# Second attention block of a four-block transformer kernel: keys and values from one product, layer norm on ScalarE, a pipeline of seven steps

## Chip, cores and metric

The kernel runs on one core of a Trainium2 chip. A core has TensorE (PE in the profile), VectorE (DVE), ScalarE (ACT), GpSimd (POOL) and SyncE (SP, which only issues transfers here). The metric is the time of one execution on the device in microseconds (us). Everything is float32.

## What is computed

Sixteen sequences of 128 tokens with 256 features pass through four residual blocks. The change is in the third one, a gated attention in its linear form:

```python
a = layernorm(x)                      # audio
Q = elu(a @ Wq.T + bq) + 1
K = elu(ctx @ Wk.T + bk) + 1
V = ctx @ Wv.T + bv
KV = einsum('btd,bte->bde', K, V);  K_sum = K.sum(axis=1)
o = (Q @ KV) / (Q * K_sum + 1e-6)     # elementwise quotient
o = o @ Wo.T + bo
x = x + tanh(g) * (layernorm(a + o) * gamma + beta)
```

The first block is a softmax attention, the second a product-key mixture of experts with a dense layer beside it, the fourth a routed feed-forward layer with eight experts of which each token takes one. In the code `elu(z) + 1` is written as `min(exp(z), 1) + relu(z)`.

## The kernel before

A tile is one sequence: 128 tokens on the 128 partitions, 256 features along the free side, so there are T = 16 tiles. Each block is a software pipeline over the tiles. The engines run separate instruction streams; semaphores (`c["kv"]`, `c["xn"]`, ...) tie them together, and each engine works strictly in its own written order. `pipeline` calls a step function with the step number t, its parity q and the list `live` of stages that have a tile in this step; stage k of step t works on tile t - k. The first steps are unrolled, the middle ones lie in a loop of two steps per pass, and the last ones (the drain) are unrolled again.

- `step_a`, `step_b`, `step_c` are the first, second and third block. `step_b` and `step_c` overlap at their border: with `LAG_C = 1`, step 0 of block c stands behind step 17 of block b on every engine, step 1 behind 18, and step 2 behind 19, the last of block b.
- In `step_c` the work on a tile is: statistics of x (L721 to L342 by `ln_stats`: bn_stats L338, bn_aggr L340, the epsilon L342), 1/sqrt on GpSimd (`ln_rstd`, L351), normalising on VectorE (`ln_apply`, L346), two transposes on TensorE (L1085) and a copy by ScalarE (L1008), the Q product (L1257), its exp and relu on ScalarE (L1023, L1025) and the sum of both on VectorE (L711). The context tile `ctxb` is loaded by SyncE (L386); TensorE makes K in one bank, starting it with a product of a row of ones by the bias row (L1275) and adding the context product (L1277), and V in another bank (L1279). ScalarE takes exp and relu of K from the bank (L1034, L1035), VectorE joins them (L706) and adds the bias to V (L757).
- K^T V with the sum of K as column 257 is L1288, its copy L1042, Q (KV) L1298. The denominator is L717, its reciprocal L736, the quotient L742, the output product L1266, the residual L768, its statistics L752 to L763; GpSimd turns statistics into a scale and a shift by `scale_and_shift` (L473, L474, L477); ScalarE normalises (L1000); GpSimd multiplies by gamma, adds beta and adds to x (L493, L495, L497). Statistics of the new x (L721, L731, L733), scale and shift, normalising on ScalarE (L1048), transposes, copy (L1014), the gate product (L1307) and its bias (L773) prepare the fourth block. GpSimd also adds the output bias to the normalised input (`audio`, L500).
- SyncE in `load_c`: step t loads the context of tile t (from tile 2 on only once the K and V products of tile t - 2 are done), then two pieces of 512 KB of the fourth block's weights (L392; the first of them waits for the last x of block b, L698), then stores the finished x of tile t - 7 (L397).
- There are eight steps' worth of stages in block c (stage 7 is the gate product), so 23 steps. `kept_dots` holds banks 4 and 5, `table_dots` banks 2 and 3.
- Behind block c, VectorE and TensorE compute the routing (L783 on), and from about 517 us `step_f` does the fourth block in 23 slots.

The order of block c on TensorE, the engine's full step before, is: gate transposes, input transposes, Q product, output product, K, V, K^T V, Q (KV), gate product.

## Time and profile before

| | us |
|---|---|
| three runs: lowest, median, highest | 702.73, 705.43, 706.0 |
| the profiled execution, its own time | 705.3 |
| its span | 703.6 |
| block c's matmuls until the routing begins | 360.9 to 496.2 |
| mean granted TensorE clock | 0.955 |

The span runs from the first to the last instruction of the profiled execution; 1.7 us of its own time lie around it. In the profile a group is a source line with an engine and a tile name; "busy" is the sum of its bars. The bars of neighbouring instructions of one engine overlap by some hundredths of a microsecond, so the distance of two starts is what an instruction costs its engine. A float32 matmul appears as two records (a transpose as one). The chain of waits is followed back from the end of the execution: each piece is either work or what released it. "Clock" is the granted clock of TensorE as a share of 2.4 GHz.

### The profile page before, as it was taken

What the parts mean: (1) busy time and instruction counts of PE and PEld (TensorE: products, weight loads), DVE (VectorE), ACT (ScalarE), POOL (GpSimd) and SP (SyncE); (2) the same over time, 40 slices, a digit from 0 to 9 for tenths busy, and PEclk for the clock granted to TensorE, in tenths of its full rate; (3) what the DMA queues carried; (4) which work ended last, traced back from release to release, by engine and by line L of the source; (5) the groups of instructions that cost most, each with busy time, mean ns of one, the idle gap of its engine ahead of it and who ended that gap; (6) DMA issues with size and microseconds to landing.
All of it is one profiled execution on the core that took longest, in us unless ns stands there. A gap on an engine that the chain in (4) does not pass through costs nothing.

```text
span 703.6 us, 13259 instructions
## 1 busy us (share of the span) xinstructions
PE 631.4 (90%) x3588; PEld 524.7 (75%) x3589; DVE 528.4 (75%) x1387; ACT 319.9 (45%) x686; POOL 446.1 (63%) x460
## 2 busy tenths in 40 slices
PE   5799679999999999999889999995449999999993
PEld 5787446777777777776678888884448999999992
DVE  3587999999999999999836898986734545455441
ACT  2344455666666666665434555553012323323230
POOL 2111677999999999999752676767025565656551
PEclk9999889999999999999999999997559999999998
DMA  6623000000000000000007656540101111211110
GB/s 217 238 84 112 1 0 1 1 1 1 0 0 0 0 0 0 0 0 1 0 1 262 210 161 210 162 148 30 63 15 49 47 62 45 58 44 48 55 37 8
DMA packets 19729, 41.73 MB, mean 59 GB/s; under 512 B 4014, under 2 KB 12207, under 8 KB 19057
## 3 DMA queue, kind: packets, MB, share of 16 engines
q1 hardware_dynamic: 14400, 26.24, 11.5%
q0 software_dynamic: 3312, 8.13, 4.0%
q10 hardware_dynamic: 1984, 6.98, 2.8%
q8 instruction: 14, 0.23, 0.1%
q14 instruction: 19, 0.15, 0.1%
HBM read 37.14 MB, written 5.11 MB: 60 GB/s over the span
## 4 chain that ended last, share of the span: by engine, by line
PE 47%; DVE 26%; issue 16%; DMA 6%; POOL 2%; ACT 1%; DVEq 1%; SPq 0%; POOLq 0%; ACTq 0%
PE bank L1359 9%; DVE kept_dots L600 8%; DVE region L605 5%; PE table_dots L1345 5%; DMA region<-tokens,index_in 4%; PE kept_dots L1345 4%; PE table_dots L1203 3%; PE bank L1085 2%; PE kept_dots L1277 2%; PE bank L1137 2%; PE kept_dots L1279 2%; PE table_dots L1288 2%; PE bank L1257 2%; PE bank L1298 2%; PE bank L1266 2%
## 5 line engine op out<-in xcount | busy, mean ns | idle before, releaser
L436 POOL TENSOR_TENSOR region<-region 128x1024 f32<-128x1024 f32 x64 | 124.6, 1960 | 13.0 <-PE bank L1163 13.0
L351 POOL TENSOR_TENSOR rstd<-ve,neg_half 128x1 f32<-128x1 f32 x55 | 30.5, 554 | 100.4 <-DVE ve L342 100.3
L444 POOL TENSOR_TENSOR region<-region 128x1088 f32<-128x1088 f32 x32 | 82.1, 2567 | 11.4 <-ACT region L943 11.4
L943 ACT ACTIVATE region<-region,rz 128x1088 f32<-128x1088 f32 x64 | 76.5, 1199 | 19.3 <-DVE region L605 12.1
L1359 PE MATMUL bank<-region 128*128 x368 | 83.4, 380 | 0.8 <-DVE region L861 0.8
L600 DVE SCALAR_TENSOR_TENSOR kept_dots<-region,table_dots 128x1024 f32<-128x1024 f32 x64 | 81.6, 1275 | 1.7 <-issue 1.5
L1154 PEld LDWEIGHTS bank<-xT,region 128*128 128x128 f32 x512 | 65.1, 201 | 19.6 <-issue 9.5
L605 DVE TENSOR_TENSOR region<-kept_dots,region 128x1024 f32<-128x1024 f32 x64 | 77.3, 1208 | 0.0
L1154 PE MATMUL bank<-xT,region 128*128 128x128 f32 x512 | 66.1, 285 | 10.6 <-ACT region L949 7.4
L1359 PEld LDWEIGHTS bank<-region 128*128 128x128 f32 x368 | 68.1, 190 | 9.5 <-issue 1.2
L515 POOL DMA_INDIRECT region<-tokens,index_in x23 | 34.8, 1512 | 60.4 <-DVE region L871 38.2
L1071 ACT ACTIVATE region<-table_dots,region 128x128 f32<-128x128 f32 x96 | 27.4, 369 | 84.7 <-PE table_dots L1345 84.7
L1203 PE MATMUL table_dots<-region,xT 128*128 128x512 f32 x128 | 60.7, 618 | 5.1 <-DVE kept_dots L600 3.8
L1146 PE MATMUL bank<-region 128*128 128x256 f32 x256 | 61.9, 385 | 2.1 <-DVE xs L698 2.1
L1170 PE MATMUL bank<-region 128*128 128x256 f32 x256 | 57.9, 379 | 0.0
L1146 PEld LDWEIGHTS bank<-region 128*128 128x128 f32 x256 | 47.2, 194 | 8.0 <-DVE xs L698 2.7
L1170 PEld LDWEIGHTS bank<-region 128*128 128x128 f32 x256 | 47.4, 190 | 5.8
L955 ACT ACTIVATE region<-bank 128x512 f32<-128x512 f32 x32 | 19.1, 596 | 68.8 <-PE bank L1163 68.8
L1071 ACT ACTIVATE region<-kept_dots,region 128x128 f32<-128x128 f32 x88 | 25.2, 369 | 52.3 <-PE kept_dots L1345 52.3
L1203 PEld LDWEIGHTS table_dots<-region,xT 128*128 128x128 f32 x128 | 23.6, 195 | 32.6 <-issue 23.9
L1345 PEld LDWEIGHTS table_dots<-xT,region 128*128 128x128 f32 x384 | 46.0, 197 | 2.4 <-DVE xT L881 1.8
L1345 PE MATMUL table_dots<-xT,region 128*128 128x128 f32 x384 | 46.3, 280 | 1.4 <-DVE xT L881 1.4
(198 smaller groups left out, 1382.1 us busy)
## 6 DMA issues: line engine op xcount, KB each, us to landing
region<-in_w SPq DMA_DIRECT2D x32, 512.0 KB, 4.8
ctxb<-in_ctxT SPq DMA_DIRECT2D x32, 128.0 KB, 2.1
xs<-in_x SPq DMA_DIRECT2D x16, 128.0 KB, 2.1
tokens<-xs SPq DMA_DIRECT2D x16, 128.0 KB, 4.5
region<-in_demb ACTq DMA_DIRECT2D x1, 1024.0 KB, 4.9
region<-in_wup ACTq DMA_DIRECT2D x1, 1024.0 KB, 4.8
region<-in_wdn ACTq DMA_DIRECT2D x1, 1024.0 KB, 5.6
region<-in_uemb ACTq DMA_DIRECT2D x1, 1024.0 KB, 4.9
```

What stands on the lines that cost most here:

```text
L436: pool.tensor_tensor(score[:, r, h, 0:HID].rearrange("p (a b) -> p a b", b=NK), simE[:, r, h, 0:NX].unsqueeze(2).to_broadcast([P, NX, NK]) ...
L444: pool.tensor_tensor(score[:, q, h + 1], score[:, q, h], score[:, q, h + 1], ALU.add)\
L600: dve.scalar_tensor_tensor(out=kept_dots[:, :], in0=score[:, r, h, 0:HID], scalar=top[:, r, h, TOP - 1:TOP], in1=table_dots[:, :], op0=ALU ...
L605: dve.tensor_tensor(score[:, r, h, 0:HID], kept_dots[:, :], score[:, r, h, 0:HID], ALU.mult)\
L943: act.activation(score[:, q, h], score[:, q, h], ACT.Silu, scale=rz[:, q, h:h + 1])\
L1071: last = act.activation(hTd[:, r, m * P:(m + 1) * P], banks[2 + 2 * r + g][:, (m % 4) * P:(m % 4 + 1) * P], ACT.Relu, bias=b1s[:, bass.ds( ...
L1146: last = pe.matmul(y_b, hT[:, r, m * P:(m + 1) * P], wdns[:, m], start=(m == 0), stop=False)
L1154: last = pe.matmul(up_b[:, m * P:(m + 1) * P], wups[:, k, (4 * g + m) * P:(4 * g + m + 1) * P], xT[:, q, k], start=(k == 0), stop=(k == KC ...
L1170: last = pe.matmul(y_b, pickT[:, q, m * P:(m + 1) * P], uembs[:, m], start=False, stop=(m == IC - 1))
L1203: last = pe.matmul(banks[2 + g], xT[:, q, k], dembs[:, k, g * BANK:(g + 1) * BANK], start=(k == 0), stop=(k == KC - 1))
L1345: last = pe.matmul(banks[2 + 2 * r + g][:, m * P:(m + 1) * P], w1_slot[r][:, k, (4 * g + m) * P:(4 * g + m + 1) * P], xT[:, r, k], start=( ...
L1359: last = pe.matmul(banks[6][:, 0:D], hTd[:, q, m * P:(m + 1) * P], w2s[:, bass.ds(e, 1), m].rearrange("p a n -> p (a n)"), start=(m == 0), ...
```

## The change

- The K and V products become one product of 512 columns (L1254 of the changed file) into bank 1, without the bias product. VectorE adds both biases with one instruction of 512 elements (L767) into `kv_c`, which takes the place of `v_c` and `k1`. ScalarE takes exp of the K half of `kv_c` and then, after a wait for that (`kx`), relu in place (L1016, L1018).
- The input layer norm is applied by ScalarE as x * scale + shift (L1050) in place of VectorE; GpSimd therefore makes a shift as well (three instructions in place of one).
- K and V of tile t are made in step t in place of t + 1, and the later stages are renumbered: seven stages, 22 steps. Every engine's order inside the step is new, statistics and their follow-ups on VectorE are spread between other work, and the banks are assigned anew (Q product bank 4, Q (KV) bank 5, input transposes bank 6, gate transposes and gate product bank 0).
- SyncE's code is as before. The K and V semaphore that its context loads wait for now fires in step t.

The core of the diff (initial waits of the unrolled steps and the removed lines of the old order are cut):

```diff
-        v_c, at3 = carve(region3, at3, 2, D + 1)
-        k1, at3 = carve(region3, at3, 2, D)
+        kv_c, at3 = carve(region3, at3, 2, 2 * D + 1)
...
+        r_bkv = rowb[:, D:3 * D]
...
             def step_c(t, q, live):
+                if 1 in live:
+                    pool.wait_ge(c["xn"], t)
+                    pool.tensor_tensor(audio[:, tile_of(t - 1)].rearrange("p a d -> p (a d)"), xn[:, 1 - q], r_bo, ALU.add)\
+                        .then_inc(c["ab"], 1)
+                if 5 in live:
...
+                    scale_and_shift(rstd3[:, r:r + 1], shift3[:, r:r + 1], ve3[:, r:r + 1], mv3[:, r, 0:1],
+                                    d["rstd"], d["shift"], s)
                 if 0 in live:
...
-                    ln_rstd(pool, q, t, c["ve"], c["rstd"])
...
+                    pool.wait_ge(c["ve"], t + 1)
+                    scale_and_shift(rstd[:, q:q + 1], shift[:, q:q + 1], ve[:, q:q + 1], mv[:, q, 0:1],
+                                    c["rstd"], c["shift"], t)
+                if 4 in live:
...
                     pool.wait_ge(c["n"], s + 1)
...
+                    pool.tensor_tensor(x_at(s), x_at(s), res[:, q], ALU.add).then_inc(c["x"], 1)
+                if 3 in live:
...
+                    scale_and_shift(rstd2[:, r:r + 1], shift2[:, r:r + 1], ve2[:, r:r + 1], mv2[:, r, 0:1],
+                                    c["rstd2"], c["shift2"], s)
...
+                if 1 in live:
+                    s, r = t - 1, 1 - q
+                    dve.wait_ge(c["kex"], s + 1)
+                    dve.scalar_tensor_tensor(out=kv_c[:, r, 0:D], in0=kexp[:, r], scalar=1.0, in1=kv_c[:, r, 0:D],
+                                             op0=ALU.min, op1=ALU.add).then_inc(c["k1"], 1)
...
+                if 0 in live:
+                    dve.wait_ge(c["kv"], t + 1)
+                    wait(dve, c["kvm"], t - 1)
+                    dve.tensor_tensor(kv_c[:, q, 0:2 * D], banks[1][:], r_bkv, ALU.add).then_inc(c["vb"], 1)
...
+                if 4 in live:
+                    s = t - 4
+                    dve.wait_ge(c["x"], s + 1)
+                    dve.bn_stats(stats3[:, q, :], x_at(s)).then_inc(ln3_bn, 1)
+                if 1 in live:
+                    s, r = t - 1, 1 - q
+                    dve.wait_ge(c["qex"], s + 1)
+                    dve.scalar_tensor_tensor(out=q1T[:, r], in0=qexp, scalar=1.0, in1=q1T[:, r],
+                                             op0=ALU.min, op1=ALU.add).then_inc(c["q1"], 1)
...
+                if 1 in live:
+                    s, r = t - 1, 1 - q
+                    act.wait_ge(c["vb"], s + 1)
+                    wait(act, c["k1"], s - 1)
+                    act.activation(kexp[:, r], kv_c[:, r, 0:D], ACT.Exp).then_inc(c["kx"], 1)
+                    act.wait_ge(c["kx"], s + 1)
+                    act.activation(kv_c[:, r, 0:D], kv_c[:, r, 0:D], ACT.Relu).then_inc(c["kex"], 1)
...
+                if 0 in live:
...
+                    held(act, c["shift"], 2 * t + 2)
+                    wait(act, c["xT"], t - 1)
+                    wait(act, c["ab"], t - 1)
+                    act.activation(xn[:, q], x_at(t), ACT.Identity, bias=shift[:, q:q + 1],
+                                   scale=rstd[:, q:q + 1]).then_inc(c["xn"], 1)
...
+                if 0 in live:
...
+                    pe.wait_ge(ld_cc[q], loads(t, q))
+                    wait(pe, c["vb"], t)
                     for k in range(KC):
...
+                        last = pe.matmul(banks[1][:], ctxb[:, q, k], wkvs[:, k], start=(k == 0), stop=(k == KC - 1))
                     last.then_inc(c["kv"], 1)
...
-                    pe.matmul(banks[4][:, 0:D], ones[0:1, :], r_bk[0:1], start=True, stop=False)
...
+                if 0 in live:
...
+                    pe.wait_ge(c["xn"], t + 1)
+                    wait(pe, c["xTs"], t)
+                    transpose2(banks[6], xn[:, q], c["xT"])
...
-            pipeline(pe, T, 5, step_a, then=(5, step_b, LAG_B, (8, step_c, LAG_C, None)))
+            pipeline(pe, T, 5, step_a, then=(5, step_b, LAG_B, (7, step_c, LAG_C, None)))
```

The order of the changed ScalarE step: exp and relu of K (t - 1), normalising of the residual (t - 4) and of the new x (t - 6), copy of the input transposes (t - 1), copy of the gate transposes (t - 6), the input layer norm (t), exp and relu of Q (t - 1), the two copies of K^T V (t - 1). That of GpSimd: audio (t - 1), scale and shift of the new x (t - 5), of the input (t), gamma, beta and x (t - 4), scale and shift of the residual (t - 3).

**TensorE, the border of block b and block c.** L1146, L1163 and L1170 (L1166, L1183, L1190 in the changed file) are block b's dense product, transposes and expert product. Before, from the expert product of block b's step 18 to the first product of its step 19, with step 1 of block c between them:

```order
L1170 MATMUL bank7<-region1 128x256 x8
L1085 MATMUL bank1<-ident,xn 128x128 x2
L1275 MATMUL kept_dots<-rowb,ones 128x256
L1277 MATMUL kept_dots<-region4,ctxb 128x256 x2
L1279 MATMUL kept_dots<-region4,ctxb 128x256 x2
L1146 MATMUL bank7<-region1 128x256 x4
```

And now:

```order
L1190 MATMUL bank7<-region1 128x256 x8
L1254 MATMUL bank1<-region4,ctxb 128x512 x2
L1284 MATMUL kept_dots<-xT,region4 128x128 x4
L1290 MATMUL table_dots<-region3 128x257 x2
L1105 MATMUL bank6<-ident,xn 128x128 x2
L1166 MATMUL bank7<-region1 128x256 x4
```

Between the last two steps of block b, block c now has the 512-column product, the Q product and K^T V of tile 0, and the transposes of tile 1, which come last before block b's next product.

**TensorE, one full step of block c.** Before:

```order
L1085 MATMUL bank1<-ident,region3 128x128 x2
L1085 MATMUL bank1<-ident,xn 128x128 x2
L1257 MATMUL bank0<-xT,region4 128x128 x4
L1266 MATMUL bank7<-region4,region3 128x256 x2
L1275 MATMUL kept_dots<-rowb,ones 128x256
L1277 MATMUL kept_dots<-region4,ctxb 128x256 x2
L1279 MATMUL kept_dots<-region4,ctxb 128x256 x2
L1288 MATMUL table_dots<-region3 128x257 x2
L1298 MATMUL bank6<-region3 128x128 x4
L1307 MATMUL bank7<-wgates,region2 128x8 x2
```

Now:

```order
L1254 MATMUL bank1<-region4,ctxb 128x512 x2
L1263 MATMUL kept_dots<-region3 128x128 x4
L1105 MATMUL bank0<-ident,region3 128x128 x2
L1284 MATMUL kept_dots<-xT,region4 128x128 x4
L1290 MATMUL table_dots<-region3 128x257 x2
L1297 MATMUL bank0<-wgates,region2 128x8 x2
L1105 MATMUL bank6<-ident,xn 128x128 x2
L1312 MATMUL bank7<-region4,region3 128x256 x2
```

The three products L1275, L1277 and L1279 are one, L1254, at the head of the step; the input transposes moved from near the head to near the end.

**VectorE, the end of a full step of block c.** Before (L346 is the layer norm, L757 the bias of V):

```order
L742 TENSOR_TENSOR region3<-bank7,region3 128x256
L346 TENSOR_SCALAR xn<-xs,mv,rstd 128x256
L752 BN_STATS stats2<-region3 128x6
L757 TENSOR_TENSOR region3<-kept_dots,rowb 128x256
L761 BN_AGGR mv2<-stats2 128x2
L763 TENSOR_SCALAR ve2<-mv2 128x1
L768 TENSOR_TENSOR region3<-bank6,region3 128x256
L773 TENSOR_TENSOR logits<-bank7,rowb 128x8
```

Now (L767 adds both biases, L775 takes the statistics of the new x, L779 joins exp and relu of Q):

```order
L758 TENSOR_TENSOR region3<-kept_dots,region3 128x256
L763 BN_AGGR mv2<-stats2 128x2
L767 TENSOR_TENSOR region3<-bank1,rowb 128x512
L771 TENSOR_SCALAR ve2<-mv2 128x1
L775 BN_STATS stats3<-xs 128x6
L779 SCALAR_TENSOR_TENSOR region3<-region2,region3 128x256
L784 TENSOR_TENSOR logits<-bank0,rowb 128x8
L789 BN_AGGR mv3<-stats3 128x2
```

The layer norm is gone from VectorE, the bias addition has twice the width, and the statistics of the new x (tile t - 4), which wait for GpSimd in the same step, stand ahead of the joining of Q.

## Rows read from the trace of the kernel before

**Rows 1.** Windows view: us, PE, PEld, DVE, ACT, POOL busy (instructions), clock, DMA share, GB/s

```profile
440.00:460.00 20.00, 20.00 (x123) 17.05 (x122) 18.77 (x54) 10.56 (x32) 14.87 (x33) 1.00 0.58 180
```

**Rows 2.** Chain of waits, K and V in one full step: start us, us, what

```profile
424.51 0.62 PE kept_dots L1275 x2
425.13 1.06 PE kept_dots L1277 x4
426.20 0.86 PE kept_dots L1279 x4
```

**Rows 3.** Chain of waits, first and last tiles of block c (L1275 begins K)

```profile
372.75 4.46 DMA ctxb<-in_ctxT
377.25 0.69 PE kept_dots L1275 x2
...
403.31 0.62 PE kept_dots L1275 x2
...
466.99 0.62 PE kept_dots L1275 x2
...
496.19 18.00 issue
```

**Rows 4.** Timeline, 512-column products in block b: start us, us, engine, line, what

```profile
302.58 0.19 PEld L1203 LDWEIGHTS table_dots<-region,xT 128*128 128x128 f32 x1 [0.24 <-issue]
...
303.01 0.19 PEld L1203 LDWEIGHTS table_dots<-region,xT 128*128 128x128 f32 x1 [0.24 <-issue]
```

**Rows 5.** VectorE groups, 405 to 465 us: busy, mean ns, idle before

```profile
L736 DVE RECIPROCAL region<-region 128x256 f32<-128x256 f32 x9 | 15.8, 1753 | 0.0
L346 DVE TENSOR_SCALAR xn<-xs,mv,rstd 128x256 f32 x8 | 6.2, 770 | 0.0
L717 DVE TENSOR_SCALAR region<-region 128x128 f32<-128x128 f32 x16 | 3.9, 285 | 0.7
L706 DVE SCALAR_TENSOR_TENSOR region<-region 128x256 f32<-128x256 f32 x9 | 3.9, 430 | 1.1 <-issue 1.1
...
L757 DVE TENSOR_TENSOR region<-kept_dots,rowb 128x256 f32<-128x256 f32 x9 | 3.6, 403 | 0.0
```

**Rows 6.** VectorE group in block b, 512 elements from a bank, 200 to 300 us

```profile
L671 DVE TENSOR_TENSOR region<-bank,max_b 128x512 f32<-128x512 f32 x6 | 4.1, 676 | 0.0
```

**Rows 7.** GpSimd groups, 405 to 465 us (a power; the audio addition)

```profile
L473 POOL TENSOR_TENSOR rstd<-ve,neg_half 128x1 f32<-128x1 f32 x18 | 10.7, 595 | 0.0
...
L500 POOL TENSOR_TENSOR region<-xn,rowb 128x256 f32 x8 | 5.8, 728 | 0.0
```

**Rows 8.** Timeline, the layer norm beside an idle GpSimd

```profile
386.06 0.40 DVE L346 TENSOR_SCALAR xn<-xs,mv,rstd 128x256 f32<-128x256 f32 x1
```

**Rows 9.** Timeline, the layer norm beside a busy GpSimd

```profile
427.60 0.64 POOL L495 TENSOR_TENSOR region<-region,rowb 128x256 f32<-128x256 f32 x1
427.62 0.77 DVE L346 TENSOR_SCALAR xn<-xs,mv,rstd 128x256 f32 x1
```

**Rows 10.** Timeline, border of block b and block c

```profile
351.64 0.55 POOL L351 TENSOR_TENSOR rstd<-ve,neg_half 128x1 f32<-128x1 f32 x1 [0.49 <-DVE ve L342]
...
356.61 0.65 PE L1163 MATMUL bank<-ident,region 128*128 128x128 f32 x4 [1.76 <-DVE region L660]
...
360.38 2.48 POOL L468 TENSOR_TENSOR region<-region 128x1088 f32<-128x1088 f32 x1
...
363.32 1.89 PE L1146 MATMUL bank<-region 128*128 128x256 f32 x8
...
371.31 0.48 DVE L698 SCALAR_TENSOR_TENSOR xs<-bank,gate,xs 128x256 f32<-128x256 f32 x1 [6.78 <-PE bank L1170]
```

**Rows 11.** ScalarE group, 405 to 465 us: a layer norm of 256 elements

```profile
L1048 ACT ACTIVATE region<-xs,shift,rstd 128x256 f32 x8 | 4.8, 601 | 0.0
```

**Rows 12.** Windows view, the clock in the drain of block c (columns of rows 1)

```profile
478.00:482.00 4.00, 2.26 (x17) 1.81 (x15) 3.61 (x10) 1.47 (x3) 2.81 (x7) 1.00 0.09 29
482.00:486.00 4.00, 2.75 (x10) 1.90 (x10) 2.34 (x10) 1.47 (x3) 3.42 (x10) 0.69 0.10 33
```

More of the change, by code:

```diff
@@ L1268, in step_c @@
[L1268 to L1280 removed]
+                if 0 in live:
+                    if isinstance(t, int) and t == 0:
+                        pe.wait_ge(ld_cw, 48)
+                        pe.wait_ge(b["ex"], T)
+                    pe.wait_ge(ld_cc[q], loads(t, q))
+                    wait(pe, c["vb"], t)
+                    for k in range(KC):
+                        last = pe.matmul(banks[1][:], ctxb[:, q, k], wkvs[:, k], start=(k == 0), stop=(k == KC - 1))
@@ L1283, in step_c @@
                     s = t - 2
-                    pe.wait_ge(c["k1"], s + 1)
-                    pe.wait_ge(c["vb"], s + 1)
-                    wait(pe, c["kvms"], s)
-                    for k in range(KC):
-                        last = pe.matmul(banks[2 + k][:, 0:D + 1], k1[:, q, k * P:(k + 1) * P], v_c[:, q],
-                                         start=True, stop=True)
-                    last.then_inc(c["kvm"], 1)
-                if 3 in live:
-                    s, r = t - 3, 1 - q
                     pe.wait_ge(c["kvms"], s + 1)
@@ new lines, in step_c @@
+                if 1 in live:
+                    s, r = t - 1, 1 - q
+                    if isinstance(t, int) and t == 1:
+                        pe.wait_ge(b["zz"], HEADS * T)
+                        pe.wait_ge(b["pick"], HEADS * T)
+                        pe.wait_ge(b["tailz"], T)
+                        pe.wait_ge(c["ones"], 1)
+                    pe.wait_ge(c["xTs"], s + 1)
+                    wait(pe, c["qex"], s)
+                    for o in range(KC):
+                        for k in range(KC):
+                            last = pe.matmul(banks[4][:, o * P:(o + 1) * P], wqcs[:, k, o * P:(o + 1) * P], xT[:, r, k],
+                                             start=(k == 0), stop=(k == KC - 1))
+                    last.then_inc(c["qT"], 1)
+                    pe.wait_ge(c["k1"], s + 1)
+                    wait(pe, c["kvms"], s)
+                    for k in range(KC):
+                        last = pe.matmul(banks[2 + k][:, 0:D + 1], kv_c[:, r, k * P:(k + 1) * P], kv_c[:, r, D:2 * D + 1],
+                                         start=True, stop=True)
+                    last.then_inc(c["kvm"], 1)
@@ L1303, in step_c @@
+                if 6 in live:
+                    s = t - 6
                     pe.wait_ge(d["xTs"], s + 1)
-                    wait(pe, d["lgs"], s)
-                    wait(pe, c["r"], at_most(t - 3, T))
                     for k in range(KC):
-                        last = pe.matmul(banks[7][:, D:D + E], xT3[:, k], wgates[:, k], start=(k == 0), stop=(k == KC - 1))
+                        last = pe.matmul(banks[0][:, D:D + E], xT3[:, k], wgates[:, k], start=(k == 0), stop=(k == KC - 1))
@@ L1308, in step_c @@
                     last.then_inc(d["lg"], 1)
-            pipeline(pe, T, 5, step_a, then=(5, step_b, LAG_B, (8, step_c, LAG_C, None)))
+                if 0 in live:
+                    if isinstance(t, int) and t == 0:
+                        pe.wait_ge(b["act2"], 2 * T)
+                    pe.wait_ge(c["xn"], t + 1)
+                    wait(pe, c["xTs"], t)
+                    transpose2(banks[6], xn[:, q], c["xT"])
+                if 2 in live:
+                    s = t - 2
+                    if isinstance(t, int) and t == 2:
+                        pe.wait_ge(b["x"], T)
+                    pe.wait_ge(c["ao"], s + 1)
+                    wait(pe, c["r"], s)
+                    for k in range(KC):
+                        last = pe.matmul(banks[7][:, 0:D], den[:, q, k], wocs[:, k], start=(k == 0), stop=(k == KC - 1))
+                    last.then_inc(c["oo"], 1)
```

241 lines of the change are left out of this document (85 added, 156 removed).

## Prediction, made before the changed kernel ran

> **What bounds the kernel now.** I read the page first, then the windows view for stretches of the third block (block c), then the chain of waits, and at last the timeline at the block's two ends. The span is 703.6 us; the profiled execution took 705.3 us, so 1.7 us lie around the span, and it stands 0.1 us below the median of 705.43. In the stretch of full steps TensorE is busy for all of 20 us, VectorE for 18.77, GpSimd for 14.87 and ScalarE for 10.56 [rows 1]. A modelled matmul bar alone proves little, but the chain runs through TensorE from one matmul to the next there. Block c has four parts [rows 3]. The first K product that waits is that of tile 2: its context was issued at 372.75, took 4.46 us, and the product starts at 377.25. Four tiles later (403.31) the steps are full. The next nine take 63.68 us, 7.08 each. The last K (tile 15) starts at 466.99, and the routing begins at 496.19, 29.2 us later. The four light steps, without the gate's stages, take 26.06 us. The sum below has one term for each part; blocks a, b and d are untouched, and their orders are the same.
>
> **A full step on TensorE.** Removed: the bias product, 0.62 us, the K product, 1.06, and the V product, 0.86, together 2.54 [rows 2]. Added: two float32 matmuls of 512 columns, four passes of 0.43 (the distance of two starts [rows 4]), 1.72. The other products keep their shapes. That is 7.08 - 0.82 = 6.26 us if TensorE stays the bound. The gain is not from the width: eight passes of half the width cost the same. It is the bias product and the 0.2 us that the pass behind it loses (1.06 against 0.86).
>
> **Does something else stop it at more than 6.26?** VectorE's 18.77 of 20 us are 6.64 of its 7.08. It loses the layer norm, 0.77 [rows 5], and its bias addition grows from 0.40 [rows 5] to 0.68, the price of 512 elements read from a bank [rows 6]: 6.64 - 0.77 + 0.28 = 6.15. The waits of bn_aggr for its own bn_stats now lie behind other work. GpSimd's 14.87 of 20 are 5.26 a step; two small instructions of about 0.2 join for the input's shift: 5.7. ScalarE's 10.56 are 3.7 a step; with the layer norm it is 4.3, and relu now waits for exp. So three engines lie within a tenth of each other, and the hand-overs count. The closest one is VectorE's statistics of the new x (tile t - 4). They wait for GpSimd's last wide operation of the same step. GpSimd gets there after two groups of scale and shift, each a power of 0.60 [rows 7] and two small ones, and three wide operations of 0.64 [rows 9]: about 3.9 us after VectorE's epsilon for tile t - 5, which ends 0.9 into the step. So the statistics can start near 5.0, and the distance of starts puts them near 4.9 on VectorE itself. A tenth is lost, and the step ends near 6.0 to 6.2. I take **6.35** for the full step: TensorE's 6.26 and a little jitter. The bounds are 6.26 and 6.9 (the first rival).
>
> **One cost of the two together.** In the fill, with GpSimd idle, the layer norm took 0.40 us [rows 8]; in the full step it started beside a wide GpSimd operation and took 0.77, ending 0.15 after that operation [rows 9]. So VectorE's 256-element scalar operations already wait for GpSimd, and the change removes the longest of these waits. Left are the two joins of exp and relu and the denominators [rows 5], and each may meet a GpSimd bar.
> The Trainium skill (SBUF — State Buffer, section SBUF: two separate sides) calls the port pair that VectorE and GpSimd share an exclusive lock, held for the whole instruction, by a VectorE operation with two SBUF inputs or in a two-port mode. By that rule the joins and the denominators exclude all of GpSimd's bars; rows 9 agree for the layer norm. What it would give is the first rival.
>
> **Light steps.** The same 0.82 comes off: 26.06 holds one step of 7.08, so the other three are 6.33 each; four steps at 5.5 are 22.0. VectorE and GpSimd have less to do there.
>
> **The border with block b.** Here the new order costs. Between TensorE's steps 18 and 19 of block b stood the transposes of tile 0 and its K and V (2.8 us). Now there stand the 512-column product (1.72), the Q product, K^T V and the transposes of tile 1. Those need the input norm of tile 1, so GpSimd's scale and shift. GpSimd reaches them only after block b's last sum, which runs from 360.38 to 362.86 [rows 10], then the audio addition (0.73 [rows 7]) and the group (0.95): 364.6. ScalarE's layer norm (0.60, as L1048 [rows 11]) and semaphores follow: the transposes run near 365.4. TensorE's step 19 of block b starts near 365.7, where it started at 363.32 [rows 10]: **+2.4 us**. Everything behind it follows: x of tile 15 (371.31 [rows 10]), the weight loads that wait for it, the context of tile 2 queued behind them, so 377.25 becomes 379.65. One step earlier there is a smaller wait of the same kind. Epsilon is done at about 351.5 [rows 10], scale and shift at 352.65, the norm at 353.3, and only then can TensorE begin step 18, 2.9 us later than now. Of that it has 1.8 us of idle (it waits up to 356.61 for VectorE [rows 10]); the last 1.0 is inside the 365.7, covered by GpSimd's lateness. Bounds: 0 and +3.
>
> **The clock.** Before, TensorE had tile 1's work to do while the context of tile 2 was on its way. Now the product of tile 2 stands first in step 2, so TensorE is idle from 373.5 to 379.65, some 6 us. In the drain the clock fell after a stretch in which TensorE was busy for 2.26 of 4 us (1.00, then 0.69 [rows 12]). I expect a short fall to the lower level, 1.2 GHz, from which the light steps start. If it does not fall, the cost is 0; if it stays low for as long as the idle lasted, 6 us at half rate lose 3.0. I take **+1.5**.
> The Trainium skill (TensorE: Matmul & The Clock Gate, section Part 1: The HAM clock gate (the "warmup" mystery)) says that an idle array falls to half rate and busy matmuls release it. By it the term is above nothing; this case's trace has the fall, not this gap.
>
> **The drain.** 29.2 us from the last K to the routing. Counted by the same hand-overs for the new order: the join of K near +7.0, K^T V 9.2, its copy 10.5, denominators 11.0, reciprocal (1.75 [rows 5]) 13.2, quotient 14.0, output product and its statistics 16.6; GpSimd, still with tile 14, is free at 18.1, scale and shift 19.0, norm 19.7, gamma to x 21.8, statistics 22.8, the last scale and shift 23.8, norm 24.4, transposes, copy, gate at the low clock 27. I take **27.2**, -2.0; bounds 25.5 and 29.2.
>
> **The sum** against 705.3: border +2.4; clock +1.5; light steps 22.0 - 26.06 = -4.06; full steps 9 x (6.35 - 7.08) = -6.57; drain -2.0. Together -8.7: **696.6 us**, 1.3% below the median.
>
> **Rivals.**
> 1. The VectorE-GpSimd pair becomes the bound. GpSimd's 5.7 and VectorE's joins and denominators (2 x 0.43 + 2 x 0.285 = 1.43 [rows 5]) exclude each other: 7.1, less some 0.2 of overlapping starts, 6.9 a step. For it: 0.77 against 0.40. Against: only the 0.15 us after the release was not hidden there. Time: 696.6 + 9 x 0.55 = 701.6.
> 2. Slower, by one ring. VectorE's statistics of x, join of Q, logits, aggregate, then the next step's statistics, denominators and epsilon (2.3 us by bars), and GpSimd's two groups and three wide operations (3.8), with hand-overs 0.3: 6.4. If also K's join holds GpSimd (0.43), Q's join waits for a power (0.6) and the denominators for the audio addition (0.73), the ring is 8.1 us and the time 696.6 + 9 x 1.75 = 712. It decides for slower from 7.75 a step (709.2). Against it: GpSimd's idle hides some, and three full collisions every step are many.
> 3. The change saves no step time because the wide product, alone in bank 1, waits for its own evacuation: VectorE adds the biases near the end of its step (about 4.8 us in), and TensorE comes back after 6.3. Slack 1.5. If VectorE runs 2 us behind, a step is near 7.0: 702.5.
>
> **Chances.** Forecast 0.60 (its own range 693 to 699.5). Rival 1: 0.20, about half of it below 701.9. Rival 2: 0.08. Rival 3 with a longer low clock or a larger border: 0.12, a third of it below 701.9 and a little above 709. A measurement of this kernel tells about 0.5% from no change, so 701.9 to 709.0 is "the same". Faster 0.60 + 0.10 + 0.05 = 0.75; slower 0.09; same 0.16. Range: down to 692.5 (full step 6.26, drain 25.5, clock 0), up to 703.5, past rival 1 with its low clock.
>
> **What would show it.** TensorE idle some 6 us ahead of tile 2's product, and the clock below 1.00 there; four light steps of 5.5 and nine full ones near 6.35 between starts of L1254, with the chain on TensorE; the last x of block b near 373.7; 27 us from the last L1254 to the routing. VectorE or GpSimd in the chain of the full steps, or joins (L744, L779) with a mean well above 0.43, would be rival 1 or 2. I am wrong if full steps stay above 6.9, or if TensorE's step 19 of block b starts where it did.

## The result, and the profile after

| | before | changed |
|---|---|---|
| median | 705.5 us | 702.74 us |
| profiled execution | 705.3 us | 702.77 us |
| its span | 703.6 us | 701.1 us |

The ratio is 0.9966, with a 95% interval of 0.995 to 0.9983: faster by 0.34%, 2.4 us, where 8.7 were forecast. The gain is real by its interval, but under the 0.5% that the prediction counted as faster. The time itself lies in the stated range of 692.5 to 703.5, near its upper end.

Each part of block c is read from its own two rows. Below are the starts of the K/V product of tiles 2, 6 and 15 from TensorE's timeline, and from the chain of waits the row at which the routing begins. They answer to [rows 3].

```profile
378.50 3.78 PE L1254 MATMUL bank<-region,ctxb 128*128 128x512 f32 x4 [5.96 <-DMA ctxb<-in_ctxT]
...
402.90 1.45 PE L1254 MATMUL bank<-region,ctxb 128*128 128x512 f32 x3
...
461.30 1.02 PE L1254 MATMUL bank<-region,ctxb 128*128 128x512 f32 x2
```

```profile
491.40 0.00 DVE region L807
```

The table counts from block b's x of tile 13. Before (its row now stands under "The border" below):

```profile
350.15 0.48 DVE L698 SCALAR_TENSOR_TENSOR xs<-bank,gate,xs 128x256 f32<-128x256 f32 x1 [2.27 <-PE bank L1170]
```

| part of block c | before | now | difference | forecast |
|---|---|---|---|---|
| x of tile 13 to K/V of tile 2 | 27.10 | 29.61 | +2.51 | +2.4 |
| four light steps, with the low clock | 26.06 | 24.40 | -1.66 | -2.56 (clock +1.5, steps -4.06) |
| nine full steps | 63.68 | 58.40 | -5.28 | -6.57 |
| drain | 29.2 | 30.1 | +0.9 | -2.0 |
| sum | 146.04 | 142.52 | -3.52 | -8.73 |

The light-step difference holds one slow step: 8.04 from product to product, where the next three take 5.45. In that step the K/V product and the Q (KV) product behind it run at the low clock (3.58 and 1.62 us by their starts, against 1.72 and 0.89). So the clock costs 2.6 here and the four steps alone would be 21.8. Outside block c the profiled execution is 1.0 us longer.

**The gap and the clock.** Windows view (columns as [rows 1]):

```profile
372.50:376.50 4.00, 0.05 (x1) 0.00 (x0) 3.44 (x8) 0.60 (x1) 1.30 (x4) 1.00 0.56 170
376.50:378.50 2.00, 0.00 (x0) 0.00 (x0) 0.00 (x0) 0.00 (x0) 0.37 (x1) 0.56 0.92 340
378.50:382.50 4.00, 4.00 (x6) 1.93 (x7) 0.00 (x0) 0.00 (x0) 0.00 (x0) 0.50 1.02 388
382.50:386.50 4.00, 4.00 (x25) 3.77 (x25) 1.56 (x4) 1.71 (x7) 0.00 (x0) 0.86 0.98 335
```

TensorE has nothing from 372.6 to 378.5 (the row of 378.50 above: it waits for the context load), and the clock goes to its lower level, 1.2 GHz. By its bar the K/V product takes 3.78 us there and 1.88 elsewhere.

**The border.** Timeline; x of tile 13 and 15, GpSimd's sum and small groups, ScalarE's norm, TensorE's transposes and block b's step 19. They answer to [rows 10].

```profile
348.89 0.48 DVE L703 SCALAR_TENSOR_TENSOR xs<-bank,gate,xs 128x256 f32<-128x256 f32 x1 [2.27 <-PE bank L1190]
...
359.21 2.49 POOL L468 TENSOR_TENSOR region<-region 128x1088 f32<-128x1088 f32 x1
...
361.66 0.72 POOL L482 TENSOR_TENSOR region<-xn,rowb 128x256 f32<-128x256 f32 x1
...
362.35 0.72 POOL L473 TENSOR_TENSOR rstd<-ve,neg_half 128x1 f32<-128x1 f32 x1
...
363.67 0.60 ACT L1050 ACTIVATE xn<-xs,shift,rstd 128x256 f32<-128x256 f32 x1 [3.58 <-issue]
...
364.32 0.44 PE L1105 MATMUL bank<-ident,xn 128*128 128x128 f32 x2 [0.38 <-ACT xn L1050]
...
364.60 1.89 PE L1166 MATMUL bank<-region 128*128 128x256 f32 x8
...
372.59 0.48 DVE L703 SCALAR_TENSOR_TENSOR xs<-bank,gate,xs 128x256 f32<-128x256 f32 x1 [6.51 <-PE bank L1190]
```

That is the chain forecast: block b's sum (L468), audio addition, scale and shift, norm, transposes, step 19. From x of tile 13 to x of tile 15 it takes 23.70 us, before 21.16.

**A full step.** The chain of waits from 405 to 455 us has no TensorE in its leading lines; it runs through GpSimd. First that summary, then the timeline of one step.

```profile
by line: POOL rstd L473 24.8%; issue 14.0%; POOL region L503 10.3%; POOL xs L505 10.1%; POOL region L482 9.9%; POOL region L501 9.6%; POOL shift L477 7.9%; POOL shift L474 6.1%; DVE region L722 3.1%; DVE ve L727 1.3%; POOLq L482 0.7%; POOLq
```

```profile
441.49 0.55 POOL L473 TENSOR_TENSOR rstd<-ve,neg_half 128x1 f32<-128x1 f32 x1
...
442.00 0.41 DVE L779 SCALAR_TENSOR_TENSOR region<-region 128x256 f32<-128x256 f32 x1
442.01 0.45 POOL L474 TENSOR_TENSOR shift<-mv,minus_one 128x1 f32<-128x1 f32 x1
...
443.00 0.73 POOL L482 TENSOR_TENSOR region<-xn,rowb 128x256 f32 x1 [0.27 <-issue]
...
443.32 0.68 DVE L722 TENSOR_SCALAR region<-region 128x128 f32<-128x128 f32 x2
...
443.92 0.14 DVE L727 TENSOR_SCALAR ve<-mv 128x1 f32<-128x1 f32 x1
...
444.14 0.55 POOL L473 TENSOR_TENSOR rstd<-ve,neg_half 128x1 f32<-128x1 f32 x1 [0.42 <-DVE ve L727]
...
446.42 0.60 ACT L1050 ACTIVATE xn<-xs,shift,rstd 128x256 f32 x1 [1.55 <-POOL shift L477]
...
447.07 0.44 PE L1105 MATMUL bank<-ident,xn 128*128 128x128 f32 x2 [0.52 <-ACT xn L1050]
```

GpSimd does three groups of scale and shift (a power and two small multiplications each) and four wide operations a step, and in the middle it waits 0.42 us for L727, the variance of the third norm. That 0.14-us instruction stands on VectorE behind the denominators, which run beside GpSimd's audio addition. The input norm, its transposes and TensorE wait for the second group of that row. The steps alternate between 6.33 and 6.75 us: in the longer ones GpSimd also stands idle for 0.27 us ahead of the audio addition (443.00).

**The shared pair.** VectorE groups from 405 to 465 us, against [rows 5]:

```profile
L722 DVE TENSOR_SCALAR region<-region 128x128 f32<-128x128 f32 x18 | 7.0, 431 | 0.0
...
L744 DVE SCALAR_TENSOR_TENSOR region<-region 128x256 f32<-128x256 f32 x10 | 4.1, 410 | 0.0
...
L779 DVE SCALAR_TENSOR_TENSOR region<-region 128x256 f32<-128x256 f32 x9 | 3.7, 409 | 0.0
```

The joins are no longer than before (430). The denominators are: 431 ns against 285. An earlier step shows how (first denominators, variance, GpSimd's audio addition and its next power):

```profile
410.28 0.73 POOL L482 TENSOR_TENSOR region<-xn,rowb 128x256 f32<-128x256 f32 x1
410.34 0.95 DVE L722 TENSOR_SCALAR region<-region 128x128 f32<-128x128 f32 x2
...
411.21 0.14 DVE L727 TENSOR_SCALAR ve<-mv 128x1 f32<-128x1 f32 x1
...
411.43 0.55 POOL L473 TENSOR_TENSOR rstd<-ve,neg_half 128x1 f32<-128x1 f32 x1 [0.42 <-DVE ve L727]
```

The first of the two denominators starts inside the audio addition and takes 0.75 us here and 0.48 at 443.32, where it starts later: in each of eight steps it ends 0.08 to 0.09 us behind the end of the addition. Then the second (0.28), the variance and the power follow. So GpSimd's wait is 0.42 us in all eight steps (411.43 to 457.23), wherever in the addition the denominators start.

GpSimd's small L474 took 0.45 us beside a join at 442.01, where it takes 0.19 alone. So a collision lengthens whichever comes second. The Trainium skill (SBUF — State Buffer, section SBUF: two separate sides) has the pair as an exclusive lock for VectorE operations with two SBUF inputs; whichever starts first holds the pair to its end; the trace agrees for the join at 442.00 and L474 at 442.01 (both end by 442.46). Which of the rule's cases the denominators belong to, with one tensor input, no run here shows.

### The profile page after: what moved, and what is told of

The parts are those of the page before. It is cut to its first block, busy times and chain, and to the rows that moved or that the text cites. A ratio compares the mean times of both kernels' runs of the same rounds, so it can differ in the third digit from the quotient of the medians.

```text
span 701.1 us, 13151 instructions
## 1 busy us (share of the span) xinstructions
PE 622.1 (89%) x3492; PEld 508.9 (73%) x3493; DVE 519.3 (74%) x1371; ACT 328.8 (47%) x702; POOL 451.7 (64%) x492
## 4 chain that ended last, share of the span: by engine, by line
PE 33%; DVE 26%; issue 20%; POOL 11%; DMA 7%; ACT 2%; DVEq 1%; POOLq 0%; SPq 0%; ACTq 0%
PE bank L1364 9%; DVE kept_dots L605 8%; DVE region L610 5%; DMA region<-tokens,index_in 5%; PE table_dots L1350 4%; PE kept_dots L1350 4%; PE table_dots L1223 3%; POOL rstd L473 3%; PE bank L1157 2%; PE bank L1105 1%; PE bank L1166 1%; DVE max_b L669 1%; DVE region L684 1%; POOL region L503 1%; POOL xs L505 1%
## 5 line engine op out<-in xcount | busy, mean ns | idle before, releaser
L351 POOL TENSOR_TENSOR rstd<-ve,neg_half 128x1 f32<-128x1 f32 x39 | 21.7, 556 | 67.0 <-DVE ve L342 67.0
L473 POOL TENSOR_TENSOR rstd<-ve,neg_half 128x1 f32<-128x1 f32 x64 | 35.5, 555 | 45.4 <-DVE ve L740 20.5
L1166 PE MATMUL bank<-region 128*128 128x256 f32 x256 | 61.8, 385 | 1.5 <-DVE xs L703 1.5
L1190 PE MATMUL bank<-region 128*128 128x256 f32 x256 | 57.9, 379 | 0.0
L1166 PEld LDWEIGHTS bank<-region 128*128 128x128 f32 x256 | 47.1, 194 | 7.0 <-DVE xs L703 1.7
L1190 PEld LDWEIGHTS bank<-region 128*128 128x128 f32 x256 | 47.4, 190 | 5.8
```

Source lines behind the costliest of these rows:

```text
L473: pool.tensor_tensor(scale, ve, neg_half[:, :], ALU.pow).then_inc(scaled, 1)
L1166: last = pe.matmul(y_b, hT[:, r, m * P:(m + 1) * P], wdns[:, m], start=(m == 0), stop=False)
L1190: last = pe.matmul(y_b, pickT[:, q, m * P:(m + 1) * P], uembs[:, m], start=False, stop=(m == IC - 1))
```

## Experiments

All were run beside the kernel before; a ratio is to it. The parts come from one profiled execution of each kernel: "block c" is from x of tile 13 to the routing reduction (before 145.7, changed 142.2), "full" the mean of nine full steps (7.08, 6.49), and "drain" from the last K/V product to that reduction (before 28.95, changed 29.8).

**Context load ahead of the wait.**
```
-                if 1 in live:          # SyncE, load_c
+                if 2 in live:
                     if isinstance(t, int):
                         sp.wait_ge(b["x"], T)
                     ...
-                    ... [:, bass.ds((t - 1) * n, n)]
+                    ... [:, bass.ds((t - 2) * n, n)]
```


> Edit: SyncE asks for the expert weights one step later, so that the context load of tile 2 no longer stands behind its wait for block b's last x and behind the first weight load. Theory (the idle time of TensorE ahead of tile 2's product, 6.4 us, is this load, and the fall of the granted clock just behind it comes from that idle time): tile 2's product starts about 373, next to the last x of block b, no step at 8.0 us follows it (5.5 instead), and block c is shorter by up to 5.9 + 2.6 = 8.5 us, at least 4, since other waits of steps 1 and 2 may take part of the place; the whole 695 to 699 us against 702.7. Rival (the load stands in place of work that is late anyway, the scale and shift and the input transposes of tile 2 behind x of tile 15): tile 2's product starts early but its Q^T and transposes wait, and the gain is under 2 us; the clock falls all the same.


Measured: 695.22 us, ratio 0.9862 (0.9839 to 0.9884); block c 134.5, 7.7 less. TensorE's timeline and the same windows as above:

```profile
373.31 1.88 PE L1254 MATMUL bank<-region,ctxb 128*128 128x512 f32 x4
...
379.74 1.98 PE L1254 MATMUL bank<-region,ctxb 128*128 128x512 f32 x4 [0.81 <-DMA ctxb<-in_ctxT]
```

```profile
372.50:376.50 4.00, 4.00 (x23) 2.94 (x22) 2.96 (x8) 0.11 (x1) 0.94 (x3) 1.00 0.34 72
376.50:378.50 2.00, 2.00 (x14) 1.79 (x13) 1.82 (x4) 1.98 (x7) 0.74 (x1) 1.00 0.98 394
378.50:382.50 4.00, 3.19 (x15) 1.83 (x15) 3.56 (x10) 1.79 (x5) 0.94 (x3) 1.00 1.01 372
382.50:386.50 4.00, 4.00 (x22) 3.11 (x22) 3.06 (x11) 2.93 (x10) 1.58 (x4) 1.00 1.03 409
```
This is the theory. From 376.5 us on the transfers are as heavy as in the changed kernel and the clock stays at 1.00, so the fall came with the idle time and not with the transfers. Tile 2's product comes 6.1 us earlier against x of tile 13, and the step behind it is 6.43 instead of 8.04; of the 1.0 it still has over 5.45, 0.8 is a wait for the next context.

**The same edit in the kernel before.**


> Edit: the kernel before with the same change of SyncE's order as the context run (weights one step later). Theory (the wait for the context of tile 2 is a cost that the change made, since its K/V product comes first in a step and two steps after block b's last: in the kernel before TensorE waits there 0.34 us only): 0 to 0.6 us faster than the kernel before. Rival (the context load held up both kernels and the gain of the context run is simply a better load order): 3 us or more faster.


704.84 us, ratio 0.9978 (0.9963 to 0.9994); block c 0.4 shorter, as the theory had it (the rest of the 0.2% lies outside block c). So the 6-us gap is the change's own cost: before, tile 1's work filled it, and TensorE waited 0.34 us:

```profile
377.25 0.69 PE L1275 MATMUL kept_dots<-rowb,ones 1*128 1x256 f32 x2 [0.34 <-DMA ctxb<-in_ctxT]
```

**The variance ahead of the denominators.** In VectorE's step the lines of `5 in live` (ve3) move in front of those of `2 in live` (den).


> Edit: VectorE's variance of the third norm (variance plus epsilon, 0.14 us) goes ahead of the denominators. Theory (full steps of 6.49 us are a GpSimd row: ten small and four wide instructions with 0.42 us of waiting for that very variance, behind denominators that the wide GpSimd addition slows): GpSimd's wait of 0.42 us goes, full steps fall to 6.3 (TensorE's own 6.26), nine of them and those around give 1.5 to 2.5 us. Rival (TensorE and its queue set the step, GpSimd's wait is slack): full steps stay within 0.05 of 6.49 and the time within 0.3 us.


698.68 us, ratio 0.9924 (0.9905 to 0.9942); block c 138.4, so 3.8 less, full steps 6.13, most of them 6.07. The windows row of 405 to 455 us, first of the changed kernel, then of this one:

```profile
405.00:455.00 50.00, 48.22 (x285) 38.92 (x284) 45.09 (x137) 35.56 (x102) 42.23 (x101) 1.00 0.65 206
```

```profile
405.00:455.00 50.00, 50.00 (x300) 40.48 (x299) 46.93 (x145) 37.52 (x105) 44.87 (x108) 1.00 0.72 227
```
TensorE is full again, and GpSimd's wait is gone. The theory holds, but the gain is more than expected, since TensorE's own step is 6.07 and not 6.26.

**TensorE's work lengthened.** One product of 256 columns more ahead of each K/V product, computed twice.
```
+                    pe.matmul(banks[1][:, 0:D], ctxb[:, q, 0], wkvs[:, 0, 0:D], start=True, stop=True)
                     for k in range(KC):
                         last = pe.matmul(banks[1][:], ctxb[:, q, k], wkvs[:, k], ...
```


> Edit on the changed kernel: one product of 256 columns more ahead of each K/V product (the first half of it, computed once more and overwritten), about 0.45 us of TensorE in each step: it stands for the time that the K bias product took. Theory (in the full steps TensorE has 6.07 us of work and waits 0.4 us for GpSimd's row): the light steps grow by the whole price, 5.45 to 5.9, the full steps of 6.49 by 0.05 to 0.2 only, so the whole by 1.5 to 4 us. Rival (TensorE is what bounds the full steps): they grow by 0.45 as well, to 6.9, and the whole by 6 to 7 us.


703.27 us, ratio 0.9975 (0.9961 to 0.9989). Light steps 5.89 (+0.44), full steps 6.50 (+0.01), drain 28.9 from the head of its step (-0.9). TensorE is now busy for all 50 us:

```profile
405.00:455.00 50.00, 50.00 (x293) 40.44 (x292) 45.58 (x140) 34.97 (x99) 42.14 (x101) 1.00 0.65 205
```
6.07 and 0.44 make 6.51, so the full steps had just that much TensorE time to spare; the rival is out. The whole rose less than the 1.5 to 4 us expected (0.5 by the medians, block c 1.0), as the drain gave some back.

**The input norm back on VectorE.** `ln_apply` ahead of the statistics of the residual, GpSimd computes the scale only.


> Edit on the changed kernel: the input norm is applied by VectorE again, with the mean and the scale, and GpSimd computes its scale only (two of its small instructions less, 0.6 us a step with their gaps). Theory (GpSimd's row bounds the full steps, and moving the norm to ScalarE lengthened it): full steps fall from 6.49 to 6.1 to 6.3, the whole by 1.5 to 3.5 us, and GpSimd's chain gives way to TensorE's. Rival (VectorE, 0.45 us longer and then 98% busy, becomes the row that sets the step): full steps 6.5 or above, no gain or a loss.


706.52 us, ratio 1.0006 (0.9985 to 1.0026): the rival. Full steps 6.55, and from x of tile 13 to x of tile 15 26.0 us instead of 23.7. VectorE is busy for 49.36 of 50 us and its lines lead the chain:

```profile
405.00:455.00 50.00, 48.49 (x273) 37.58 (x272) 49.36 (x145) 32.87 (x93) 38.91 (x85) 1.00 0.67 211
```
The norm on ScalarE is worth 0.06 us a full step and 2.3 us at the border, although it lengthens GpSimd's row.

**Input transposes of tiles 0 and 1 one step later.**
```
+                if isinstance(t, int) and 1 <= t <= 2:      # TensorE, first in the step
+                    pe.wait_ge(c["xn"], t)
+                    wait(pe, c["xTs"], t - 1)
+                    transpose2(banks[6], xn[:, 1 - q], c["xT"])
...
-                if 0 in live:
+                if 0 in live and not (isinstance(t, int) and t < 2):
```


> Edit: TensorE's input transposes of tiles 0 and 1 of the second attention go behind block b's last two steps (ahead of the next K/V product), as they stood in the kernel before. Theory (the border costs 2.5 us because TensorE stands before them with block b's step behind it, waiting 1.7 us and 0.5 us for ScalarE's norm, and through it for a 2.5-us GpSimd sum): from x of tile 13 to the last x of block b 21.0 to 21.8 us instead of 23.7, and the whole 2 to 2.5 us faster, unless the context load of tile 2 hides it, which it should not, since SyncE waits for the last x first. Rival (other waits of the border hold TensorE in the same places): under 0.5 us.


701.77 us, ratio 0.9955 (0.994 to 0.9971). From x of tile 13 to x of tile 15 it is 21.94 us instead of 23.70, just outside the 21.0 to 21.8 expected. Block c is 2.3 shorter: 1.5 of it ahead of tile 2's product, and 1.0 in the step behind it, which takes 7.01 instead of 8.04 (the clock's part, whose size is not fixed: see below). The medians show 1.0 us only, less than the 2 to 2.5 expected. The border is as told; how much of it reaches the whole this comparison doesn't settle, as blocks a, b and d differ between executions by as much (below).

**The drain and the gate's bank, three attempts.** First the gate product in bank 5 behind the output product, the transposes waiting for their own copy, the logits ahead of the statistics of x:


> Edit: the gate product goes to bank 5 behind the output product, so that the gate transposes in bank 0 wait for their own copy and not for the logits, and VectorE adds the gate bias ahead of the statistics of the new x. Theory (the drain of 30.1 us instead of the forecast 27.2 is a chain logits, transposes, copy, gate product, logits of the next tile, with the logits queued behind a VectorE wait for GpSimd): from the last K/V product to routing 27.5 to 28.5 us, full steps unchanged within 0.05, the whole 1.5 to 2.5 us faster. Rival (GpSimd's own row of work for tiles 13 to 15 sets the end, the gate chain only follows it): the drain stays within 0.5 us of 30.1.


710.84 us, ratio 1.0096 (1.007 to 1.0121): slower, drain 34.5, full 6.87. Neither theory nor rival. The logits addition waited up to 1.0 us for the late gate product in the full steps, and behind it on VectorE stood the variance that GpSimd waits for (up to 1.2 us). Then the transposes alone in the upper half of bank 6, the gate product left where it was:


> Edit: only the bank of the gate transposes: the upper half of bank 6, which TensorE writes and ScalarE reads like the input transposes beside them; the gate product keeps bank 0 and its place. Theory A (the chain logits, transposes, copy, gate product lengthens the drain): the transposes of tile 15 no longer wait for the logits of tile 14, from the last K/V product to routing 28 to 29 us instead of 29.8, steps unchanged within 0.05, the whole 0.5 to 1.8 us faster. Theory B (after the gate bank run: what holds the drain is the row VectorE to GpSimd, x, its statistics, the third norm's scale, and the gate bank is only in its shadow): drain within 0.4 us of 29.8.


703.6 us, ratio 0.9976 (0.9959 to 0.9994), drain 29.8. The same with the logits ahead of the statistics:


> Edit: as the bank edit, and VectorE adds the gate bias ahead of the statistics of the new x. Theory A (the logits stand behind a wait for GpSimd): drain 0.5 to 1.5 us shorter than with the bank alone. Theory B (from the gate bank run: a logits addition that waits for TensorE holds up the statistics, the variance and so GpSimd; there the gate product came last in TensorE's step, here it is 1.4 us earlier): in the full steps no change, since the gate product is ready at that place, in the drain no gain or a loss under 0.5 us.


703.55 us, ratio 0.9973 (0.9954 to 0.9992), drain 30.2. Theory B in both: the drain did not fall, so the gate's bank is not what holds it.

**Three edits together** (context, variance, transposes).


> Edit: the three edits that helped alone together (context load, variance ahead of the denominators, input transposes of tiles 0 and 1 behind block b's steps). If they are independent, their parts add: block c shorter than after's 142.2 by 7.7 + 3.8 + 1.8, so 128.9, and the whole 689 to 690.5 us. If two of them share a wait (the transposes of tile 1 now stand right ahead of tile 2's product, which starts at once), up to 1.2 us less is gained: to 691.5.


690.21 us, ratio 0.9768 (0.9743 to 0.9792); block c 129.1, where the sum of the parts was 128.9. They are independent. This kernel beats the one before and the changed one. On it stand the runs that follow; its drain is 29.3 and its full step 6.14.

**GpSimd's third norm last in its step.**


> Edit on the kernel of the three edits (690.2 us): GpSimd computes the third norm's scale and shift last in its step instead of second. Theory (the drain is GpSimd's row, in which the third norm of one tile, about 1.0 us of small instructions and up to 1.1 us of waiting for its variance, stands ahead of gamma, beta and the new x of the next): the last x comes 1 to 2 us earlier, the drain falls from 29.3 to 27.5 to 28.5 us, full steps stay at 6.1, the whole 688 to 689.5 us. Rival (the third norm is late anyway, and moved last it holds up the gate transposes or the scale of the input norm): drain 29.3 or longer, full steps up to 6.5, the whole 690 to 694 us.


692.91 us, ratio 0.9824 (0.9801 to 0.9846): the rival, drain 31.0, full 6.23; in the full steps ScalarE's third norm waits up to 0.7 us for it.

**The last addition of x on VectorE** in the steps from T on, then with the gate transposes in bank 6.


> Edit on the kernel of the three edits (690.2 us): in the written-out last steps VectorE, which waits there 2 to 3 us a step, makes the last addition of the new x (0.64 us on GpSimd) for tiles 12 to 15. Theory (from the last K/V product on, a tile costs GpSimd a row of 4.11 us, third norm 1.0, gamma, beta and x 2.1, second norm 1.0, each tile behind the one before, and that row sets the end): three to four tiles at 0.5 to 0.75 us less each; the drain falls from 29.3 to 27 to 28 us, the whole by 1.3 to 2.5 us. Rival (the row is a loop through ScalarE's and VectorE's work as well, and the addition on VectorE waits in its order): drain within 0.5 us of 29.3.


692.38 us, ratio 0.9802 (0.9779 to 0.9825), drain 29.65: the rival; nothing of the expected 1.3 to 2.5 us came.


> Edit: as the run before it in this call, and the gate transposes in bank 6. Theory (the gate bank did nothing alone because GpSimd's row came later in any case; with that row shorter the chain logits, transposes, copy, gate product of the last two tiles, 2.45 us each, comes to the front): 0.3 to 1.2 us faster than without it. Rival (still in the shadow of the third norm of tile 15): within 0.3 us.


691.82 us, ratio 0.9814 (0.9789 to 0.9839), drain 29.6: by the medians 0.6 us faster, which the intervals don't separate, with the same drain. In the chain of the first of these another loop has come up where GpSimd's row was:

```profile
467.12 0.68 POOL rstd L473
...
468.84 0.59 ACT region L1033
...
469.57 0.68 PE bank L1110 x2
...
470.26 0.39 ACT region L1047
...
470.70 1.03 PE bank L1308 x4
...
471.76 0.03 DVE logits L789
471.88 0.19 DVE mv L794
```

**The logits last in VectorE's step**, alone and with the two edits above.


> Edit on the kernel of the three edits (690.2 us): VectorE's logits addition goes behind the aggregation of the third norm, last in its step. Theory (two rows are nearly equal in the drain: GpSimd's 4.1 us a tile, and a loop third norm's scale on GpSimd, norm on ScalarE, transposes, copy, gate product, logits, and behind the logits VectorE's aggregation, which the next scale waits for; the logits wait is what closes it): alone, with GpSimd's row left, 0 to 0.5 us. Rival (the loop was the real bound all along): the drain falls by 1 us or more from 29.3.


692.0 us, ratio 0.9808 (0.9773 to 0.9842), drain 29.5: no fall, so the loop alone was not the bound.


> Edit: the same on top of the last addition of x on VectorE and the gate transposes in bank 6, so that GpSimd's row is shorter and the loop is open. Theory (both rows had to go for the drain to shorten): drain 27.5 to 28.7 us instead of 29.6, the whole 0.8 to 2 us faster than without the reorder. Rival (a third row of the same length stands behind them, for one the latency of tile 15 through its stages at the low clock): within 0.5 us of 29.6.


690.1 us, ratio 0.9784 (0.9753 to 0.9815), drain 29.5: the rival. With the loop open the drain is the same; in the chain of this last kernel each tile still takes 3.85 us from one third norm's scale to the next (465.51, 469.37, 473.22), since that group waits for the statistics of the x just made.

## Why the prediction was right in sign and wrong in size

- **Border, right**: +2.51 against +2.4, by the chain it named; the idle time ahead of tile 2 (5.96 us against 6) too.
- **Clock, mis-sized**: +2.6 against +1.5, inside its bounds of 0 to 3.0. In the seven other runs with this gap the step behind it is 1.5 to 2.4 us longer than a light step, so the size is not fixed. Idle time and clock together are what the context run gave back: 7.7 us of 8.6, the rest being a new wait of 0.8 for the next context. The Trainium skill (TensorE: Matmul & The Clock Gate, section Part 1: The HAM clock gate (the "warmup" mystery)) says an idle array falls to half rate; by that rule the term is above nothing, and the two traces agree, 0.50 behind 6 us of idle time and 1.00 without it.
- **Light steps, right**: 21.8 us without the clock's part against 22.0.
- **Full steps, the step "Does something else stop it at more than 6.26?" failed**. Forecast 6.35, measured 6.49 with the chain on GpSimd. The prediction followed GpSimd from the third norm's variance to the statistics of x, 3.9 us (in the trace 4.09, from 444.14 to 448.23), and stopped there. It didn't follow the rest of GpSimd's round: the third group, the audio addition, and the wait of 0.42 for the next variance, behind denominators that collide with that addition. The whole round is 6.40 us (444.14 to 450.54), and 6.69 in the longer steps. Moving that one instruction gave 6.13. TensorE's own step was mis-sized the other way: 6.07, not 6.26. By starts, the three products took 2.45 us, not 2.54, and the new one takes 1.72, so 0.73 less and not 0.82; the other 0.27 is that the products around stand closer (with the variance moved, the one after the gate product starts 0.36 us behind it, before 0.51), which the prediction put at nothing.
- **Rival 1** named the pair of VectorE and GpSimd. The pair does have a part, in the 0.42-us wait, but not as the sum of both engines' bars (its 6.9 a step). That its time, 701.6, is near the result is luck: the drain and the clock made up the difference. Rivals 2 and 3 didn't occur. (A third of rival 3's 0.12 is 0.04; the sum of the chances for faster uses 0.05.)
- **Drain, failed by the most**: 30.1 against 27.2. The first step that failed is the join of K, forecast at 7.0 us after the last K/V product: in VectorE's timeline it comes at 8.7 (470.02), behind tile 14's denominators, which take 0.97 us a pair beside an audio addition. The residual's statistics are then done at 18.5 instead of 16.6.

```profile
468.73 0.97 DVE L722 TENSOR_SCALAR region<-region 128x128 f32<-128x128 f32 x2
...
470.02 0.41 DVE L744 SCALAR_TENSOR_TENSOR region<-region 128x256 f32<-128x256 f32 x1
```
  Next, the forecast gave GpSimd free for tile 15's second norm at 18.1. In the trace that group starts at 20.2, 1.8 us after the statistics, behind rounds of 4.11 us a tile. The lag of 2.1 us there is 2.6 at the last scale and shift, and 2.9 at the routing. In the chain, the third norm's scale at the head of three rounds (474.35, 478.46, 482.58), and the second norm's of tile 15 (481.52):

```profile
474.35 0.55 POOL rstd L473
...
478.46 0.55 POOL rstd L473
...
481.52 0.51 POOL rstd L473
...
482.58 0.55 POOL rstd L473
```
  One round holds the third norm of a tile, gamma, beta and x of the next, the second norm of the one behind; fewer steps of TensorE don't shorten it. That this order of work sets the drain is argued from the chains. What the runs show is that six edits of banks, orders and one addition left it between 29.5 and 30.2 (29.3 in the kernel some of them stand on), two others lengthened it, and where GpSimd's row was shortened another of nearly the same length came up. The shortest were 29.3 with the variance moved and 28.9 with the longer product, both edits that changed the full steps ahead of it. How to shorten it stays open.
- **Outside block c**: +1.0 us in the profiled execution. The time up to x of tile 13 goes from 347.6 to 352.3 in the profiles of all these kernels, in which blocks a and b are the same, so that part is scatter (here -1.3). From the routing to the end it is 207.7 and 208.1 in the two profiles with the old block c and 208.5 to 210.0 in those with the new one; so this part (here +2.3) goes with the change. About 0.7 of it or more recurs in the first step of the expert loop (7.0 to 7.6 us in every run with the new block c, 6.34 and 6.38 without). Its cause was not tested.

Half of the loss against the forecast is thus the drain (2.9 of 5.2 us in block c), then the full steps (1.3) and the clock (1.1).

## What to carry to other kernels

Where a change brings three engines within a tenth of each other, follow each engine's own order around a full step, with its hand-overs; a busy share of 84% (GpSimd's 42.23 of 50 us) can still be the bound, and a 0.14-us instruction behind a long one can set the step. When a product moves to the front of a step, look at what its load queues behind: the kernel before hid a 4.5-us load that the new order laid bare, and the idle time also cost the clock. In a drain, start from where each engine stands when the last tile enters, and count the rounds of the one that serves each tile several times; here that describes the chain, but no edit aimed at those rounds shortened the drain.

## What the runs showed that I had not expected

- A 128x1 operation of GpSimd took 0.45 us instead of 0.19 beside a VectorE join; the join kept its 0.41. The denominators beside GpSimd's audio addition took 0.68 to 0.97 us a pair (443.32, 468.73), where two of 285 ns [rows 5] make 0.57, and the wait of GpSimd that follows is 0.42 us in each of eight steps.
- 0.44 us more of TensorE work in each of nine full steps cost 0.01 us a step.
